# Two-layer transformer kernel: the first batch's query and key stacks moved head-half by head-half, its keys split on VectorE

## Chip, cores and metric

The kernel runs on one NeuronCore of a Trainium2 chip. The metric is the device time in microseconds (us) of the whole program, median of several executions. One execution was also profiled; all rows of the trace come from that one.

## The reference, cut to what matters

Layer 0 takes 16 batches of 512 tokens by 256 features and runs two attentions beside each other: one with 16 query heads of 64 features with a distance bias per head, and one with 16 heads of 16 features ("the small heads"), followed by a routed mixture of experts. Layer 1 is an attention with 16 small heads without a causal mask, and a gated feed-forward stage. The change is in the small-head attention of both layers:

```python
q, k, v = split(x @ w_qkv)                  # 16 heads of 16 features
q, k = rope(q), rope(k)                     # pairs (a, b) -> (a cos - b sin, b cos + a sin)
scores = einsum('bhqd,bhkd->bhqk', q, k) / sqrt(16)
out = softmax(scores) @ v
```

All of it is float32 in the reference.

## The kernel before

**Split and stacked operands.** A score matmul contracts over only 16 features. The kernel writes each float32 query and key as a sum of three bfloat16 parts, high, mid and low, and lays copies of them on 96 of the 128 partitions: queries in the order `QUERY = "hhhmml"`, keys in the order `KEY = "hmlhmh"`, 16 rows per letter. One bfloat16 matmul over 96 rows then gives the sum of the six products. These laid-out tiles are `qs` and `ks`, of shape [128, 16 heads, 512 tokens]; layer 0 has one of each, layer 1 two, used in turn. In the trace layer 1's key tiles are `next_ks`.

**From the projection to the stack.** For each batch `c` four projections (`fill_qk(c, k)`: k = 0, 1 queries, k = 2, 3 keys; the two of a side hold the first and second element of each rotated pair) land in PSUM on 128 rows. VectorE (DVE) multiplies them by cosine and sine (`products`). GpSimd (POOL) forms the rotated values (`rotate`), ScalarE (ACT) copies them to bfloat16 (`high`), POOL subtracts (`rest`), ACT copies again (`mid`), POOL subtracts again (`low`). The parts lie in `parts[k]`, one row per (feature, head). The queue of the sync engine (SP) moves them: `stack` issues, for one side and one part, one DMA for each of two `e`, from 128 rows of `parts` to 8 rows of `qs` or `ks` with 16 heads each; `again` copies rows already laid down to the rows of the other slots. A batch needs 12 DMAs of `stack` (128 KB each) and 5 of `again` (four of 256 KB and one of 512 KB). In layer 0 both sides' products use the tile `arena`, so the keys' products wait for the low part of the queries; in layer 1 each side has its own tiles.

**Order of work.** Every engine's program is written out by hand as a loop over steps `n`; batch `f = n // FRAME` is in attention while batch `c = f + 1` is prepared, and `r` is the step within the batch. Step f = -1 therefore prepares batch 0 with no attention beside it. In layer 0 a batch is 128 steps (64 for the small heads, 64 for the large ones), in layer 1 it is 64. `scores(u)` is unit u of the small heads: unit u takes one head and one block of 128 queries; heads 0 to 7 are units 0 to 31 of a batch. The first unit of a batch waits until all DMAs of its stacks have landed (semaphore `stacked`). `row_max` on DVE reads a unit's scores, and PE's third unit waits for the first row maximum.

**What else stands around the start.** In layer 0 DVE and ACT also make a bias table per head during f = -1 (`decays`, `make_bias`) and ACT's queue stores it to HBM (`keep`, 8 DMAs of 512 KB). SP issues the load of batch 1's input, `x[1]` (L1705), behind batch 0's last stack DMA, and DVE's program has batch 1's `statistics` (L1042) ahead of the first `row_max` (L946). In layer 1 the input of batch 1 is loaded ahead of the stacks. There ACT's program has batch 1's first `high` (L2097) at step 11 of batch 0, and that copy overwrites `parts`, so it waits until the previous batch's stacks have landed.

Lines of the profile: `stack` L1610 and L2285, `again` L1618 and L2293, `scores` L607 and L1803, `high` L1340 and L2097 (layer 0 and layer 1).

Of the kernel before, what the change touches and what calls it, by code (L numbers as in the profile page):

```python
# [374 lines left out]
def layer0(nc, a, x1_d, xf_d, bias_d, K):  # L375

    ctx = ExitStack()
    with ctx:
# [18 lines left out]
        ROUNDS, TOP_BIT = 15, 28  # L397
        SEARCH = FRAME * (B - 1) + 106
# [77 lines left out]
        def bias_of(h):  # L476
# [21 lines left out]
            sem(n) for n in ("rot_ready", "high_done", "rest_ready", "mid_done", "low_done", "stacked"))  # L498
        s.xp_ready, s.ssq2, s.mean_sq2, s.pow2, s.xf_ready, s.xf_stored = (sem(n) for n in ("xp_ready", "ssq2", "mean_sq2", "pow2", "xf_ready", "xf_stored"))
# [17 lines left out]
        def there(c):  # L517
            return 0 <= c < B

# [76 lines left out]
        with nc.Block() as block:  # L596
            @block.tensor
            def _(pe):

                def scores(u):  # L600
                    b, g, qt, i = at(u)
                    h, w, to = g * H + i, (qt + 1) * P, S[u % 2]
                    if u % UNITS == 0:
                        pe.wait_ge(s.stacked, 16 * STACKS * (b + 1))
                        wait(pe, s.g_max, UNITS * b)
                    wait(pe, s.max_ready, u - 1)
                    nc.tensor.matmul(to[:, 0:w], qs[0:96, h, qt * P:(qt + 1) * P], ks[0:96, h, 0:w], start=True, stop=True).then_inc(s.scores_ready, 1)  # L607
# [315 lines left out]
            def _(dve):  # L923
# [57 lines left out]
                def rope(b, m, e):  # L981
                    key = ("rope", b, m, e)
                    w = work[(1, 0, 1, 1, 0)[m]]
                    if e == 0:
                        if m == 0 and b > 0:
                            dve.wait_ge(s.g_max, UNITS * b)
                        if m == 1:
                            dve.wait_ge(s.low_done, 4 * (b + 1))
                            wait(dve, s.placed[4], 64 * b)
# [4 lines left out]
                        if m == 4:  # L994
                            if there(b + 1):
                                dve.wait_ge(s.low_done, 4 * (b + 2))
# [6 lines left out]
                def products(c, k):  # L1003
# [7 lines left out]
                    nc.vector.tensor_tensor(arena[:, e, :], W.bank(key)[:, :], cos[:, :], ALU.mult)  # L1011
                    nc.vector.tensor_tensor(arena[:, 3 - e, :], W.bank(key)[:, :], sin[:, :], ALU.mult).then_inc(W.emptied(key)[0], 1)
# [48 lines left out]
                def scale_rms(c, t):  # L1061
                    if t == 0:
                        dve.wait_ge(s.pow_rms, c + 1)
                        if c > 0:
                            dve.wait_ge(s.stacked, 16 * STACKS * c)
# [86 lines left out]
                for n in range(FIRST, LAST):  # L1152
# [59 lines left out]
                    if there(c):  # L1212
# [7 lines left out]
                        if r in (63, 66):  # L1220
                            products(c, 2 + (r - 63) // 3)
                    if c == 0 and r == 0:
# [21 lines left out]
            def _(act):  # L1244
# [89 lines left out]
                def high(c, k):  # L1334
                    act.wait_ge(s.rot_ready, 4 * c + k + 1)
                    if k == 0:
                        for half in range(NC):
                            act.wait_ge(s.w_ready, W.count(("xrT", c, half)))
                        wait(act, s.stacked, 16 * STACKS * c)
                    nc.scalar.copy(parts[k][:, 0, :], arena[:, k % 2, :]).then_inc(s.high_done, 1)  # L1340

                def mid(c, k):
                    act.wait_ge(s.rest_ready, 4 * c + k + 1)
                    nc.scalar.copy(parts[k][:, 1, :], arena[:, 2 + k % 2, :]).then_inc(s.mid_done, 1)
# [24 lines left out]
                for n in range(FIRST, LAST):  # L1369
# [48 lines left out]
                    if c == 0:  # L1418
# [6 lines left out]
                        if r == 52:  # L1425
                            keep(3, 6)
                        if r == 77:
# [8 lines left out]
            def _(pool):  # L1436
# [61 lines left out]
                def set_search(i):  # L1498
                    if i == 0:
                        pool.wait_ge(s.stacked, 16 * STACKS * B)  # L1500
# [46 lines left out]
                for n in range(FIRST, LAST):  # L1547
# [36 lines left out]
                    if there(c):  # L1584
# [9 lines left out]
                        if r in (66, 67):  # L1594
                            rotate(c, 1, r - 66)
                        if r in (73, 74):
                            rest(c, 1, r - 73)
                        if r in (78, 80):
# [3 lines left out]
            def _(sp):  # L1602

                def stack(c, side, part):
                    done = (s.high_done, s.mid_done, s.low_done)[part]
                    to, order = ((qs, QUERY), (ks, KEY))[side]
                    for e in range(2):
                        sp.wait_ge(done, 4 * c + 2 * side + e + 1)
                        row = DS * order.index("hml"[part]) + DS // 2 * e
                        sp.dma_start(to[row:row + DS // 2, :, :], parts[2 * side + e][:, part, :]).then_inc(s.stacked if part == 2 else s.first[side][part], 16)  # L1610

                def again(c, side, part, slot, slots):
                    to, order = ((qs, QUERY), (ks, KEY))[side]
                    at = order.index("hml"[part])
                    assert order[at:at + slots] == order[slot:slot + slots]
                    for k in range(slots):
                        sp.wait_ge(s.first[side][part + k], 32 * (c + 1))
                    sp.dma_start(to[DS * slot:DS * (slot + slots), :, :], to[DS * at:DS * (at + slots), :, :]).then_inc(s.stacked, 16)  # L1618
# [24 lines left out]
                for f in range(-1, B + 1):  # L1643
# [22 lines left out]
                    if there(c):  # L1666
# [7 lines left out]
                    if there(c):  # L1674
# [4 lines left out]
                    if there(c):  # L1679
# [6 lines left out]
                    if there(c):  # L1686
# [3 lines left out]
                    if there(c):  # L1690
# [4 lines left out]
                    if there(c):  # L1695
# [7 lines left out]
                    if f == -1:  # L1703
                        sp.wait_ge(s.ln, LN_STEPS)
# [10 lines left out]
def layer1(nc, a, x1_d, out_d, K, L):  # L1715

    ctx = ExitStack()
    with ctx:
# [54 lines left out]
        s.stacked = [sem("stacked0"), sem("stacked1")]  # L1773
        s.first = [[sem(f"first_{side}_{part}") for part in "hm"] for side in "qk"]
# [11 lines left out]

        def there(c):
            return 0 <= c < B

# [3 lines left out]
        with nc.Block() as block:  # L1793
            @block.tensor
            def _(pe):

                def scores(n):
                    b, g, qt, i = at(n)
                    h = g * H + i
                    if n % UNITS == 0:  # L1800
                        pe.wait_ge(s.stacked[b % 2], 16 * STACKS * (b // 2 + 1))
# [158 lines left out]
            def _(dve):  # L1960
# [6 lines left out]
                def products(c, k):  # L1967
                    a2, e = divmod(k, 2)
                    w = turned[a2]
                    if k == 0:  # L1970
                        wait(dve, s.low_done, 4 * c)
# [3 lines left out]
                    nc.vector.tensor_tensor(w[3 - e][:, :], W.bank(key)[:, :], sin[:, :], ALU.mult).then_inc(W.emptied(key)[0], 1)  # L1975

# [58 lines left out]
                for n in range(FIRST, LAST):  # L2035
# [16 lines left out]
                    if there(c):  # L2052
# [6 lines left out]
                        if r == 14:  # L2059
                            products(c, 3)  # L2060
                        if r in (21, 23):
# [16 lines left out]
            def _(act):  # L2078
# [14 lines left out]
                def high(c, k):  # L2093
                    act.wait_ge(s.rot_ready, 4 * c + k + 1)
                    if k == 0 and c > 0:
                        act.wait_ge(s.stacked[(c - 1) % 2], 16 * STACKS * ((c - 1) // 2 + 1))
                    nc.scalar.copy(parts[k][:, 0, :], turned[k // 2][k % 2][:, :]).then_inc(s.high_done, 1)  # L2097

                def mid(c, k):
                    act.wait_ge(s.rest_ready, 4 * c + k + 1)  # L2100
# [67 lines left out]
            def _(pool):  # L2168
# [65 lines left out]
                for n in range(FIRST, LAST):  # L2234
# [12 lines left out]
                    if there(c):  # L2247
# [4 lines left out]
                        if r == 17:  # L2252
# [3 lines left out]
                        if r == 23:  # L2256
                            rest(c, 1)
                        if r == 27:
# [14 lines left out]
            def _(sp):  # L2273
# [5 lines left out]
                def stack(c, part, side):  # L2279
                    done = (s.high_done, s.mid_done, s.low_done)[part]  # L2280
                    to, order = ((qs, QUERY), (ks, KEY))[side]
                    for e in range(2):
                        sp.wait_ge(done, 4 * c + 2 * side + e + 1)
                        row = DS * order.index("hml"[part]) + DS // 2 * e
                        sp.dma_start(to[c % 2][row:row + DS // 2, :, :], parts[2 * side + e][:, part, :]).then_inc(s.stacked[c % 2] if part == 2 else s.first[side][part], 16)  # L2285

                def again(c, side, part, slot, slots):
                    to, order = ((qs, QUERY), (ks, KEY))[side]
                    at = order.index("hml"[part])
                    assert order[at:at + slots] == order[slot:slot + slots]  # L2290
                    for k in range(slots):
                        sp.wait_ge(s.first[side][part + k], 32 * (c + 1))
                    sp.dma_start(to[c % 2][DS * slot:DS * (slot + slots), :, :], to[c % 2][DS * at:DS * (at + slots), :, :]).then_inc(s.stacked[c % 2], 16)  # L2293
# [7 lines left out]
                for f in range(-1, B + 1):  # L2301
# [3 lines left out]
                    if there(c):  # L2305
# [75 lines left out]
def rotary_tables():  # L2381
# [12 lines left out]
    for n, freq in (("0", f(1.0) / np.power(f(10000.0), np.arange(half0, dtype=f) / f(half0))),  # L2394
# [3 lines left out]
        ang = np.tile(np.repeat(ang, 2, axis=0), (2, 1)) if n == "0" else np.repeat(ang, HS, axis=0)  # L2398
# [5 lines left out]
def pairs_apart(w, interleaved):  # L2404
# [4 lines left out]
    if interleaved:  # L2409
        qk = qk.reshape(D, 2, HS, DS // 2, 2).transpose(0, 1, 4, 3, 2)  # L2410
    else:
        qk = qk.reshape(D, 2, HS, 2, DS // 2).transpose(0, 1, 3, 4, 2)
# [65 lines left out]
```

## Time and profile before

| | |
|---|---|
| device time, median of 3 runs | 4307.74 us (4303.22 to 4311.44) |
| device time of the profiled execution | 4295.71 us |
| its span in the trace | 4293.7 us |
| PE busy | 3886.7 us, 91% |
| DVE, ACT, POOL busy | 71%, 60%, 57% |
| a batch of layer 1, steady | 77 us |
| start of the first scores of layer 0 and of layer 1 | 83.42 us and 3065.37 us from the span's start |

Times in rows are microseconds from the start of the span. The 2 us between the span and the device time lie outside the traced instructions and are not touched by the change.

### The profile page before, as it was taken

Reading aid. Unit: us, or ns where it says so; the run is one execution under the profiler, and the core shown is the slowest. Engines: PE = TensorE matmul, PEld = TensorE weight load, DVE = VectorE, ACT = ScalarE, POOL = GpSimd, SP = SyncE. Lnnn points to the kernel's source line nnn. Section 1 sums busy time; section 2 is a strip of 40 time slices with the busy share of each in tenths; the row PEclk is TensorE's granted clock in tenths of the full one; section 3 lists DMA queues with packets and bytes.
Section 4 is the critical chain, followed back from the end, with each engine's and each line's share of the span. In section 5 each row is a group of like instructions: output and inputs, shape, how many; then the busy total and the mean of one; then the engine's idle time right before and its main releaser. Section 6 shows DMA issues by size and latency. Waiting matters only on the chain. (4 is left out here: it accounts for less than half of the span.)

```text
span 4293.7 us, 104555 instructions
## 1 busy us (share of the span) xinstructions
PE 3886.7 (91%) x37020; PEld 2545.1 (59%) x37020; DVE 3031.7 (71%) x8812; ACT 2584.6 (60%) x6210; POOL 2458.6 (57%) x3902
## 2 busy tenths in 40 slices
PE   3999999999999999999999999758699999999998
PEld 1565656655656556655565566445466666666666
DVE  4676776776777767767767676772577878778776
ACT  2656556556566566565565565402477777777776
POOL 3657557566576575575665665566445455454552
PEclk8999999999999999999999999879899999999999
DMA  5323334334243243343342432124423324333230
GB/s 129 73 77 89 79 75 94 77 88 94 60 104 79 70 93 79 73 89 80 85 94 65 99 80 78 37 66 94 71 49 56 61 48 64 55 53 63 47 57 24
DMA packets 168162, 316.53 MB, mean 74 GB/s; under 512 B 21536, under 2 KB 111968, under 8 KB 162528
## 3 DMA queue, kind: packets, MB, share of 16 engines
q1 hardware_dynamic: 162528, 300.42, 33.3%
q0 software_dynamic: 3968, 5.25, 0.7%
q8 instruction: 301, 4.93, 0.5%
q10 hardware_dynamic: 1152, 4.19, 0.3%
q14 instruction: 213, 1.74, 0.2%
HBM read 126.43 MB, written 32.36 MB: 37 GB/s over the span
## 5 line engine op out<-in xcount | busy, mean ns | idle before, releaser
L1457 POOL TENSOR_SCALAR l_prob_wo<-l_prob_wo,l_recip_g 128x384 f32<-128x384 f32 (+3 forms) x768 | 927.5, 1218 | 293.3 <-DVE l_recip_g L965 289.3
L1964 DVE TENSOR_REDUCE l_neg_max<-l_bank 128x1 f32<-128x512 f32 x1024 | 680.8, 684 | 259.2 <-PE l_bank L1803 257.3
L2090 ACT ACTIVATE l_pts<-l_bank 128x512 f32<-128x512 f32 x1024 | 593.3, 597 | 296.1 <-PE l_bank L1818 287.3
L1279 ACT ACTIVATE l_prob_wo<-l_prob_wo,l_neg_max_g 128x128 f32<-128x128 f32 (+3 forms) x1024 | 571.1, 559 | 321.3 <-DVE l_neg_max_g L959 315.6
L946 DVE CUSTOM_DVE_ANT_0 l_bank<-l_bank,l_mask 128x128 f32<-128x128 f32 (+3 forms) x1024 | 501.1, 500 | 319.6 <-PE l_bank L607 311.5
L1271 ACT ACTIVATE l_pts<-l_bank 128x128 f32<-128x128 f32 (+3 forms) x1024 | 437.8, 437 | 416.5 <-PE l_bank L625 400.3
L959 DVE CUSTOM_DVE_ANT_0 l_prob_wo<-l_bank,l_bias 128x128 f32<-128x128 f32 (+3 forms) x1024 | 475.9, 483 | 279.3 <-PE l_bank L658 257.4
L669 PE MATMUL l_bank<-ident,l_prob_wo 128*128 128x128 f32 x2560 | 431.6, 284 | 81.2 <-POOL l_prob_wo L1457 36.0
L669 PEld LDWEIGHTS l_bank<-ident,l_prob_wo 128*128 128x128 f32 x2560 | 292.9, 142 | 315.1 <-issue 181.7
L1803 PE MATMUL l_bank<-next_ks,l_qs 96*128 96x512 bf16 x1024 | 393.5, 385 | 46.5 <-DVE l_neg_max L1964 23.1
L1818 PEld LDWEIGHTS l_bank<-l_qs,next_ks 128*128 128x128 bf16 x4096 | 303.5, 97 | 181.3 <-ACT l_pts L2090 30.6
L1818 PE MATMUL l_bank<-l_qs,next_ks 128*128 128x128 bf16 x4096 | 395.4, 218 | 0.9 <-ACT l_pts L2090 0.7
L658 PE MATMUL l_bank<-l_kT,l_qT 64*128 64x128 f32 (+3 forms) x2048 | 360.6, 466 | 18.8 <-DVE l_neg_max_g L959 16.0
L2178 POOL CAST next_max_parts<-l_neg_max 128x4 bf16<-128x4 f32 x256 | 71.1, 278 | 513.8 <-DVE l_neg_max L1964 513.8
L607 PE MATMUL l_bank<-l_ks,l_qs 96*128 96x128 bf16 (+3 forms) x1024 | 307.4, 305 | 56.1 <-DVE l_neg_max L946 43.8
L686 PE MATMUL l_bank<-l_pts,l_v 128*64 128x256 f32 (+1 forms) x3072 | 341.2, 358 | 1.8
L700 PE MATMUL l_bank<-l_xnT,l_w 128*128 128x512 f32 x640 | 340.9, 616 | 0.8 <-DVE l_arena L1001 0.8
L1445 POOL CAST l_max_parts<-l_neg_max 128x4 bf16<-128x4 f32 x256 | 49.5, 193 | 490.4 <-DVE l_neg_max L946 490.1
L624 PE MATMUL l_bank<-l_qs,l_ks 128*128 128x128 bf16 x2560 | 309.7, 220 | 21.9 <-ACT l_pts L1271 20.7
L624 PEld LDWEIGHTS l_bank<-l_qs,l_ks 128*128 128x128 bf16 x2560 | 197.4, 98 | 157.4 <-ACT l_pts L1271 61.8
L1289 ACT COPY l_pts<-l_bank 128x128 f32<-128x128 f32 (+3 forms) x512 | 211.9, 414 | 121.3 <-PE l_bank L669 119.2
L1832 PE MATMUL l_bank<-l_pts,next_vpad 128*32 128x128 f32 x8192 | 276.7, 275 | 4.0 <-ACT l_pts L2090 1.0
(264 smaller groups left out, 8143.1 us busy)
## 6 DMA issues: line engine op xcount, KB each, us to landing
l_bias<-bias SPq DMA_DIRECT2D x128, 512.0 KB, 4.5
l_qs<-parts SPq DMA_DIRECT2D x192, 128.0 KB
l_qs<-l_qs SPq DMA_DIRECT2D x96, 256.0 KB
l_x<-in_x SPq DMA_DIRECT2D x32, 512.0 KB, 4.7
l_kT<-l_bias SPq DMA_DIRECT2D x128, 128.0 KB, 3.3
l_qT<-l_arena SPq DMA_DIRECT2D x128, 128.0 KB, 3.0
l_qT<-l_bias SPq DMA_DIRECT2D x128, 128.0 KB, 3.0
l_prob_wo<-in_Wo SPq DMA_DIRECT2D x15, 1024.0 KB, 4.8
```

The costliest lines, as they stand in the source:

```text
L624: m = nc.tensor.matmul(to[:, j * P:(j + 1) * P], ks[:, h, j * P:(j + 1) * P], qs[:, h, qt * P:(qt + 1) * P], start=True, stop=j < qt)
L658: nc.tensor.matmul(G4[(v + i) % 4][:, 0:w], qT[half, g, qt * P:(qt + 1) * P], kT[half, g // 2, 0:w], start=True, stop=True).then_inc(s.g_s ...
L669: m = nc.tensor.transpose(PT[i][:, j * P:(j + 1) * P], prob[qt][:, i, j * P:(j + 1) * P], ident[:, :])
L946: nc.vector.tensor_tensor_reduce(S[u % 2][:, 0:w], S[u % 2][:, 0:w], mask[:, T - w:T], -1.0, 3.0e38, ALU.add, ALU.min, neg_max[:, k:k + 1] ...
L959: nc.vector.tensor_tensor_reduce(prob[qt][:, i, :], G4[v % 4][:, 0:w], bias[:, g % 2, i, T - w:T], -1.0 / ROOT, 3.0e38, ALU.add, ALU.min, ...
L1271: nc.scalar.activation(pts[:, q % 2, i, 0:w, :], TB[u % 2][:, 0:w * P].rearrange("p (j q) -> p j q", j=w), ACT.Exp, scale=DS ** -0.5).then ...
L1279: nc.scalar.activation(prob[qt][:, i, :], prob[qt][:, i, :], ACT.Exp, bias=neg_max_g[:, k:k + 1], scale=-1.0, accum_out=sums_g[:, k:k + 1] ...
L1457: nc.gpsimd.tensor_scalar(prob[qt][:, i, :], prob[qt][:, i, :], recip_g[:, k:k + 1], None, ALU.mult).then_inc(s.g_scaled, 1)
L1803: nc.tensor.matmul(S[n % SB][:, :], qs[b % 2][0:96, h, qt * P:(qt + 1) * P], ks[b % 2][0:96, h, :], start=True, stop=True).then_inc(s.scor ...
L1818: m = nc.tensor.matmul(TB[u % 2][:, j * P:(j + 1) * P], ks[b % 2][:, h, j * P:(j + 1) * P], qs[b % 2][:, h, qt * P:(qt + 1) * P], start=Tr ...
L1964: nc.vector.tensor_reduce(neg_max[:, n % (2 * UNITS):n % (2 * UNITS) + 1], S[n % SB][:, :], AX.X, ALU.max, negate=True).then_inc(s.max_rea ...
L2090: nc.scalar.activation(pts[:, q % 2, u % H, :, :], TB[u % 2][:, :].rearrange("p (j q) -> p j q", j=NT), ACT.Exp, scale=DS ** -0.5).then_in ...
```

## The change

1. **Halves.** The rows of a projection are reordered on the host (`pairs_apart`, `rotary_tables`) so that heads 0 to 7 are partitions 0 to 63 and heads 8 to 15 are 64 to 127. `stack` now issues two DMAs of 64 rows where it issued one of 128, for every batch of both layers: 24 instead of 12.
2. **The first batch in two rounds.** A function `begin` issues for batch 0 all of heads 0 to 7 (12 `stack`, 5 `again`), then all of heads 8 to 15 (another 17); its `again`s are halved too. The first score waits for the first round (`begun`), unit 32 for the second. The load of `x[1]` in layer 0 stays behind all of it.
3. **The first batch's keys on DVE.** For batch 0 only, `rotate`, `rest` and `low` of the keys are DVE instructions right behind the products; in layer 0 they use the tile `work[1]`, so they no longer wait for the queries' low part. Two of layer 0's three `make_bias` groups and two of three `keep` groups move behind them.

```diff
+def begin():
+    for half in range(2):
+        for part in range(3):
+            stack(0, 0, part, (half,))
+        for part in range(2):
+            stack(0, 1, part, (half,))
+        again(0, 0, 0, 1, 1, half)
+        again(0, 0, 0, 2, 1, half)
+        again(0, 0, 1, 4, 1, half)
+        stack(0, 1, 2, (half,))
+        again(0, 1, 0, 3, 2, half)
+        again(0, 1, 0, 5, 1, half)
...
 def stack(c, side, part, halves=(0, 1)):
...
-    sp.dma_start(to[row:row + DS // 2, :, :], parts[2 * side + e][:, part, :])
+    for half in halves:
+        sp.dma_start(to[row:row + DS // 2, 8 * half:8 * half + 8, :], parts[k][64 * half:64 * half + 64, part, :])
...
 def scores(u):
-    if u % UNITS == 0:
-        pe.wait_ge(s.stacked, 16 * STACKS * (b + 1))
+    if u == 0:
+        pe.wait_ge(s.begun, 16 * BEGUN)
+    if u == UNITS // 2:
+        pe.wait_ge(*all_stacked(0))
+    if u % UNITS == 0 and u > 0:
+        pe.wait_ge(*all_stacked(b))
...
 def products(c, k):
-    if k == 2:
-        dve.wait_ge(s.low_done, 4 * c + 2)
+    if k == 2 and c > 0:
+        dve.wait_ge(*lowered(c, 1))
+    w = work[1] if c == 0 and a2 == 1 else arena
...
+def rotate_first_key():
+    w = work[1]
+    for e in range(2):
+        dve.wait_ge(*W.emptied(("qk", 0, 2 + e)))
+    for half in range(2):
+        nc.vector.tensor_tensor(w[:, half, :], w[:, half, :], w[:, 2 + half, :], (ALU.subtract, ALU.add)[half]).then_inc(s.key_rot, 1)
+
+def rest_first_key(e):
+    ...
+def low_first_key(e):
+    ...
...
-if r == 40:
+if r == 72:
     make_bias(6, 12)
-if r == 67:
+if r == 73:
     make_bias(12, 16)
...
 if f == -1:
+    begin()
     sp.wait_ge(s.ln, LN_STEPS)
     sp.dma_start(x[:, :, :], a["x"][1])
...
 # layer 1
 def high(c, k):
-    act.wait_ge(s.rot_ready, 4 * c + k + 1)
+    act.wait_ge(*rotated(c, k))
     if k == 0 and c > 0:
-        act.wait_ge(s.stacked[(c - 1) % 2], 16 * STACKS * ((c - 1) // 2 + 1))
+        act.wait_ge(*all_stacked(c - 1))
```

## Rows read from the trace of the kernel before

**Rows 1.** The page: span and the busiest engine.

```profile
span 4293.7 us, 104555 instructions
PE 3886.7 (91%) x37020; PEld 2545.1 (59%) x37020; DVE 3031.7 (71%) x8812; ACT 2584.6 (60%) x6210; POOL 2458.6 (57%) x3902
```

**Rows 2.** Waits at 50 to 92 us: waiter, releaser, total, times, longest.

```profile
DVE l_stats L1042 <- DMA l_x<-in_x: 21.4, 1, 21.4
...
PE l_bank L607 <- DMA l_ks<-l_ks: 12.2, 1, 12.2
```

**Rows 3.** The chain that ended last, layer 1's start: start, duration, what.

```profile
3044.11 12.18 DMA next_ks<-parts
...
3056.99 8.34 DMA next_ks<-next_ks
3065.37 1.03 PE l_bank L1803 x2
```

**Rows 4.** Timeline of SP's queue, layer 0's start: start, duration, issues.

```profile
43.23 6.54 SPq L1610 DMA_DIRECT2D l_qs<-parts  x6
...
58.52 7.42 SPq L1610 DMA_DIRECT2D l_ks<-parts  x6
76.13 1.21 SPq L1618 DMA_DIRECT2D l_ks<-l_ks  x2
77.38 1.82 SPq L1705 DMA_DIRECT2D l_x<-in_x  x1
```

**Rows 5.** Windows: engines' busy time, then PEclk, DMA share of 16 engines, GB/s.

```profile
3046.00:3056.00 10.00, 2.27 (x14) 1.65 (x12) 1.60 (x3) 2.03 (x3) 5.02 (x4) 0.79 0.57 65
3056.00:3065.00 9.00, 0.00 (x0) 0.00 (x0) 0.00 (x0) 0.00 (x0) 0.00 (x0) 0.50 0.95 133
...
58.00:72.00 14.00, 5.91 (x19) 3.74 (x18) 5.17 (x4) 4.69 (x8) 7.29 (x5) 0.74 0.74 228
```

**Rows 6.** Timeline of layer 0's start: start, duration, instructions, idle before.

```profile
39.60 3.60 PE L754 MATMUL l_bank<-l_projT,l_w_qkv 128*128 128x512 f32 x8
...
46.50 2.62 POOL L1476 TENSOR_TENSOR parts<-l_arena,parts 128x512 bf16<-128x512 f32 x2
...
50.26 2.73 DVE L940 SCALAR_TENSOR_TENSOR l_outT<-l_pts,l_pol,l_outT 128x512 f32<-128x512 f32 x4
...
56.75 6.42 DVE L940 SCALAR_TENSOR_TENSOR l_outT<-l_pts,l_pol,l_outT 128x512 f32<-128x512 f32 x4
...
62.59 2.71 POOL L1476 TENSOR_TENSOR parts<-l_arena,parts 128x512 bf16<-128x512 f32 x2
...
84.54 1.41 DVE L1042 BATCH_NORM_STATS2 l_stats<-l_x 128x6 f32<-128x256 f32 x4 [21.36 <-DMA l_x<-in_x]
...
89.00 0.29 DVE L946 CUSTOM_DVE_ANT_0 l_bank<-l_bank,l_mask 128x128 f32<-128x128 f32 x1
```

**Rows 7.** Timeline of layer 1's start.

```profile
3025.77 9.88 SPq L2285 DMA_DIRECT2D l_qs<-parts  x6
...
3027.02 5.87 DVE L1979 SCALAR_TENSOR_TENSOR l_mixT<-next_xnT,next_mu,l_prevT 128x512 f32<-128x512 f32 x4
...
3037.19 2.26 POOL L2203 TENSOR_TENSOR parts<-l_turned,parts 128x512 bf16<-128x512 f32 x2
...
3038.78 7.26 SPq L2285 DMA_DIRECT2D next_ks<-parts  x6
...
3048.09 0.63 PE L1841 MATMUL l_bank<-ident,l_xn 128*128 128x128 f32 x4 [0.44 <-DVE l_gate L2007]
```

**Rows 8.** Timeline of ACT, batch 1's first high part in layer 1.

```profile
3078.33 0.61 ACT L2097 CAST parts<-l_turned 128x512 bf16<-128x512 f32 x1
```

**Rows 9.** Timeline of SP's queue in a steady batch of layer 0.

```profile
1043.17 2.59 SPq L1610 DMA_DIRECT2D l_ks<-parts  x4
1053.84 0.33 SPq L1640 DMA_DIRECT2D l_bias<-bias  x1
```

More of the change, by code:

```diff
@@ L1602, in _, with stack, again @@
             def _(sp):
-                def stack(c, side, part):
-                    done = (s.high_done, s.mid_done, s.low_done)[part]
+                def stack(c, side, part, halves=(0, 1)):
                     to, order = ((qs, QUERY), (ks, KEY))[side]
                     for e in range(2):
-                        sp.wait_ge(done, 4 * c + 2 * side + e + 1)
+                        k = 2 * side + e
+                        sp.wait_ge(*((s.high_done, 4 * c + k + 1), (s.mid_done, 4 * c + k + 1), lowered(c, k))[part])
                         row = DS * order.index("hml"[part]) + DS // 2 * e
-                        sp.dma_start(to[row:row + DS // 2, :, :], parts[2 * side + e][:, part, :]).then_inc(s.stacked if part == 2 else s.first[side][part], 16)
-                def again(c, side, part, slot, slots):
+                        for half in halves:
+                            early = c == 0 and half == 0
+                            landed = (s.begun if early else s.stacked) if part == 2 else (s.first_begun if early else s.first)[side][part]
+                            sp.dma_start(to[row:row + DS // 2, 8 * half:8 * half + 8, :], parts[k][64 * half:64 * half + 64, part, :]).then_inc(landed, 16)
+                def again(c, side, part, slot, slots, half=None):
                     to, order = ((qs, QUERY), (ks, KEY))[side]
@@ L1673, in _ @@
                         load_bias(f, 2)
-                    if there(c):
+                    if there(c) and c > 0:
                         stack(c, 0, 1)
@@ L1689, in _ @@
                         load_bias(f, 5)
[L1690 removed]
+                    if there(c) and c > 0:
                         stack(c, 1, 1)
@@ L2277, in load_x, with stack, again @@
                     sp.dma_start(x[c % 2][:, :, :], x1_d[c * T:(c + 1) * T, :].rearrange("(t p) d -> p t d", p=P)).then_inc(s.x_loaded[c % 2], 16)
-                def stack(c, part, side):
-                    done = (s.high_done, s.mid_done, s.low_done)[part]
+                def stack(c, part, side, halves=(0, 1)):
                     to, order = ((qs, QUERY), (ks, KEY))[side]
                     for e in range(2):
-                        sp.wait_ge(done, 4 * c + 2 * side + e + 1)
+                        k = 2 * side + e
+                        sp.wait_ge(*((s.high_done, 4 * c + k + 1), (s.mid_done, 4 * c + k + 1), lowered(c, k))[part])
                         row = DS * order.index("hml"[part]) + DS // 2 * e
-                        sp.dma_start(to[c % 2][row:row + DS // 2, :, :], parts[2 * side + e][:, part, :]).then_inc(s.stacked[c % 2] if part == 2 else s.first[side][part], 16)
-                def again(c, side, part, slot, slots):
+                        for half in halves:
+                            early = c == 0 and half == 0
+                            landed = (s.begun if early else s.stacked[c % 2]) if part == 2 else (s.first_begun if early else s.first)[side][part]
+                            sp.dma_start(to[c % 2][row:row + DS // 2, 8 * half:8 * half + 8, :], parts[k][64 * half:64 * half + 64, part, :]).then_inc(landed, 16)
+                def again(c, side, part, slot, slots, half=None):
                     to, order = ((qs, QUERY), (ks, KEY))[side]
```

180 lines of the change are left out of this document (142 added, 38 removed).

## The prediction, made before the changed kernel was run

> **What bounds the kernel now.** I read the page first, then the waits around each layer's start, the chain that ended last, SP's queue, and the share of the DMA engines by windows. PE is busy 91% of the span [rows 1]; once a layer runs, PE sets the pace, and the change takes nothing from PE. So it can pay only where PE stands still: at the start of each layer, before the first scores.
>
> In layer 0, PE waits 12.2 us for `ks` to be laid down, but DVE waits 21.4 us for `x[1]` [rows 2]. These end at different places: the scores start at 83.42 us, `x[1]` lands at 84.54, and the first `row_max` runs at 89.00, behind batch 1's statistics [rows 6]. PE's third unit needs that row maximum. **The wait that ends last in layer 0 is for `x[1]`, not for the stacks.** In layer 1 `x[1]` is there long before; the chain runs through 12.18 us of key stacks and 8.34 us of their copies straight into the first scores at 3065.37 [rows 3]. There the stacks decide.
>
> **What a stack costs.** While only key stacks move, the DMA share is 0.57 of 16 engines, about nine of them, at 65 GB/s [rows 5]. A 128 KB DMA (131,072 bytes) thus takes 2.02 us, on a bit over half of the engines, and the next queues behind it on the same ones. While the copies move, the share is 0.95 at 133 GB/s: 1.57 MB of `again` take 11.8 us. A batch's stacks are 12 x 2.02 + 11.8 = 36.0 us of transfer. From the first issue at 3025.77 [rows 7] to the scores at 3065.37 [rows 3] are 39.6 us: 36.0 of transfer and 3.6 of first issue and last landing. So the transfer is saturated end to end; neither POOL nor the order of parts limits it.
>
> **The change, part by part.**
>
> *Keys on DVE.* In layer 0 PE has finished the four projections at 43.20 [rows 6]. Four products, and then six DVE instructions on SBUF tiles, follow. Such an instruction takes 0.68 us where POOL is quiet (2.73 / 4) and up to 1.60 where POOL works (6.42 / 4) [rows 6]. I take 1.1 each, between the two, since POOL is at the queries until 49.12 (46.50 + 2.62). With ACT's four copies of 0.6 us between them the keys' low parts are ready at about 51.5 instead of 65.30 (62.59 + 2.71). In layer 1 the same work starts at 3027.02, where `mix` stood, and ends at about 3034 instead of 3039.45 [rows 7]. Since the transfer is saturated, this is worth nothing by itself; its worth is that the key halves are there when round one asks for them.
>
> The Trainium skill, "SBUF — State Buffer", section "Who interferes with whom", says that VectorE and GpSimd share a port pair under an exclusive lock. The rows agree: the same form of instruction took 0.68 and 1.60 us.
>
> *Displaced work.* In layer 0 two groups of `make_bias` move behind the keys: 10 heads, on each one `tensor_scalar` and one two-tensor instruction, at most 20 x 0.68 = 13.6 us, done by 66. Nothing on DVE comes next until `x[1]` at 84.54, and that idle time of 21.4 us [rows 2] is the cover. Without it the 13.6 us would be on the path. The bias stores follow later: five of 512 KB at 228 GB/s [rows 5] take 11.5 us, so they end by 78, ahead of the first `row_max`, and `place_query`, which needs them, comes after that. In layer 1 `mix` starts 7 us later but with POOL quiet costs 4 x 0.68 = 2.7 instead of 5.87 us [rows 7], so PE's last preparation, at 3048.7 before, moves to 3049 to 3053.
>
> *Round one.* Half of the transfer, 18.0 us, and 3.6 around it, with about 0.7 lost at the front, where a query half takes 1.0 us to move but POOL delivers one only every 1.1 to 1.3 us (2.26 / 2, 2.62 / 2 [rows 6, 7]), so that the engines run dry between them: `begun` lands at 3025.77 + 22.3 = 3048. Layer 1's first scores then start at about 3050, when both preparation and `begun` allow, 15 us earlier.
>
> *What is late next.* That gain is not kept. Batch 1's first `high` sits on ACT's queue at step 11, and it waits until **both** rounds of batch 0 have landed, as it overwrites `parts`. Before, it ran at 3078.33 [rows 8], 12.96 us after the first scores; that wait was long over. Now ACT gets there at 3050 + 13 = 3063, and round two lands no earlier than one whole transfer after the first issue: 3065.4 + 0.7 for the dry front + 0.5 for more DMAs = 3066.6. Behind `high` on ACT stand the exponentials of all units, for them wait PE's value matmuls and the next turned scores; PE stops with it. So layer 1 is shifted by 3078.3 - 3066.6 = **11.7 us** and every later batch carries the shift to the end. This wait costs 3 to 4 us of the 15.
>
> *Layer 0.* `begun` lands near 65, but DVE's first `row_max` still stands behind `x[1]`, which SP issues after 34 stack DMAs instead of 17. SP's issues cost 0.61 each (1.21 / 2 [rows 4]): 34 x 0.61 = 20.7 us, hidden in 36 us of transfer. `x[1]` queues behind all of it on the same engines: the same bytes, plus 1.0 us at the dry front (a half takes 1.0 us but comes 1.3 after the last) plus 0.5 for more DMAs. I take +1.5 us for `x[1]`, and so for all of layer 0.
>
> *Batches 1 to 15.* Twelve more issues a batch, 7.3 us of SP. The tightest place is the four key stacks ahead of a bias load: 2.59 us from 1043.17, becoming 5.2 and ending at 1048.4, with the bias load's own time at 1053.84 [rows 9]. Hidden in both layers. Bytes and engines are unchanged.
>
> **A page against it.** The Trainium skill, "DMA: Bandwidth & Descriptors", section "Rules for kernel authors", says of two transfers to disjoint partition halves "Don't bother", because they serialize, and that small transfers pay mostly overhead; the section "Anatomy of one DMA" gives a fixed cost of about 2 us per DMA. Taken as a cost in series, 17 more DMAs would add 34 us at each layer's start. The rows contradict the series: 0.57 of 16 engines busy leaves no gap between stacks.
>
> **Bounds of the unknown: what one more DMA costs on the engines.** Below: nothing, from the share of 0.57. Above: half of a stack's 2.02 us, so that a half costs as much as a whole. I take 0.03 us, near the lower end, as the share is a direct reading; times 17 that is the 0.5 above.
>
> **Sum.** Against the profiled execution: 4295.7 - 11.7 + 1.5 = 4285.5. That execution lies 12.0 us under the median of the three, 4307.7, whose spread is 8.2. Against the median: 4307.7 - 10.2 = **4297.5**, 0.24% less. I call a change under 0.2% (8.6 us) none, about what a measurement of this kernel can tell; the forecast stands just outside.
>
> **Rivals.**
> - *Small DMAs cost more (slower).* With d us per additional DMA on the busy engines, each layer's second round lands 17d later, so the total is -12.2 + 1.0 + 34d, or -11.2 + 34d. It is zero at d = 0.33 and over +8.6 from d = 0.58; at the upper bound d = 1.0 it is +23, 4331. For it: nothing in the trace has stacks so small. Against it: the share of 0.57. Chance 9%.
> - *Under 0.2%.* d between 0.08 and 0.5, or PE's preparation of layer 1 is at 3053 or later and the restart is slow: -3 to -8 us, about 4302. `mix`, `relu` and the squares pass through four engines, and each hands on its delay. Chance 28%.
> - *More than forecast.* Round two lands as early as ACT asks for it, so layer 1 keeps all 15 us, and layer 0 pays nothing: 4307.7 - 15.4 = 4292. For it: layer 1's halves come from 64 rows only, and might move faster. If the halves moved much faster, `x[1]` would come earlier in layer 0 too and the sum could reach -25, 4283. Against it: every byte goes to the same 8 rows. Chance 13%.
> - *The bias stores.* At 58 to 72 us they share the engines with the stacks, 0.74 busy, 228 GB/s [rows 5]. They now collide with round one instead of the queries' copies. It moves `begun`, which nobody waits for, so nothing: it is inside the forecast.
>
> **How the numbers follow.** Forecast 50% (own range 4294 to 4301), under 0.2% by the second rival 28%, more 13%, slower 9%. A fifth of the forecast's own case lies within 0.2%. Faster: 0.40 + 0.13 + 0.02 = 0.55. Slower by over 0.2% from the first rival with d above 0.58: 0.07. Same: the rest, 0.38. The range leaves out the far end of both outer cases: 4288 to 4311.
>
> **What would show it.** First L1803 at about 3050 plus layer 0's shift of 1.5; an ACT wait of 3 to 4 us ending in a DMA ahead of L2097 at 3067; L1042 of batch 1 at 85 to 87 in layer 0 with L607 waiting at about 65; the later batches as long as before. It is wrong if L946 starts before 84, if the DMA share in the stacks' time drops under 0.5 (gaps), or if L2097 finds its buffer free.

## The result and the profile after

The changed kernel takes 4278.48 us (median of 4, 4276.76 to 4281.18); the kernel before took 4305.88 beside it (median of 4, 4303.22 to 4311.44). These medians are 27.4 us apart; the ratio, 0.9948 with a 95% interval of 0.9934 to 0.9962, stands for 22 us, with 16 to 28 in the interval. The kernel is faster, as forecast, but by more: 4278.5 lies 9.5 us under the low end of the range. The two profiled executions are 16.5 us apart (4295.71 and 4279.19) where the working had 10.2.

The page of the changed kernel: PE's work is what it was, so the time came out of gaps [rows 1].

```profile
span 4277.1 us, 104960 instructions
PE 3890.3 (91%) x37020; PEld 2548.5 (60%) x37020; DVE 3029.5 (71%) x8824; ACT 2582.6 (60%) x6210; POOL 2442.8 (57%) x3890
```

**Layer 1's start.** SP's queue in the changed kernel (start, duration, issues):

```profile
3024.13 6.55 SPq L2420 DMA_DIRECT2D l_qs<-parts  x6
3030.73 2.59 SPq L2420 DMA_DIRECT2D next_ks<-parts  x4
...
3054.09 1.21 SPq L2432 DMA_DIRECT2D next_ks<-next_ks  x2
3055.34 0.58 SPq L2409 DMA_DIRECT2D l_x<-x  x1
```

PE and ACT in the same stretch (in brackets the idle time before, and what ended it):

```profile
3048.48 0.63 PE L1945 MATMUL l_bank<-ident,l_xn 128*128 128x128 f32 x4 [0.44 <-DVE l_gate L2130]
3048.94 0.60 PE L1907 MATMUL l_bank<-next_ks,l_qs 96*128 96x512 bf16 x2
...
3060.32 0.60 ACT L2220 ACTIVATE l_pts<-l_bank 128x512 f32<-128x512 f32 x1
3060.82 0.61 ACT L2229 CAST parts<-l_turned 128x512 bf16<-128x512 f32 x1
```

The first scores (L1907) come 24.8 us after the first issue, 39.6 before [rows 3, 7], and straight behind PE's last preparation. The forecast had 24.2. But batch 1's first `high` (L2229) comes 36.7 us after the first issue and **waits for nothing**; before it came 52.6 after [rows 7, 8]. The forecast had it blocked until 40.8. The first six query stacks took SP 6.55 us, where they took 9.88 [rows 7]. From layer 1's first load of `x` to the end of the span it is 1273.85 us, before 1288.8: 15.0 less instead of 11.7.

**Layer 0's start.** SP and DVE of the changed kernel:

```profile
51.06 3.00 SPq L1670 DMA_DIRECT2D l_ks<-parts  x4
...
76.47 0.57 SPq L1783 DMA_DIRECT2D l_x<-in_x  x1
```

```profile
52.08 0.69 DVE L1060 TENSOR_TENSOR parts<-l_bias,parts 128x512 bf16<-128x512 f32 x1 [0.56 <-ACT parts L1401]
...
60.26 2.74 DVE L965 SCALAR_TENSOR_TENSOR l_outT<-l_pts,l_pol,l_outT 128x512 f32<-128x512 f32 x4
...
81.28 1.41 DVE L1090 BATCH_NORM_STATS2 l_stats<-l_x 128x6 f32<-128x256 f32 x4 [18.28 <-DMA l_x<-in_x]
...
85.74 0.29 DVE L971 CUSTOM_DVE_ANT_0 l_bank<-l_bank,l_mask 128x128 f32<-128x128 f32 x1
```

`x[1]` is still what the layer waits for, 18.3 us, but it comes 3.26 us earlier than before [rows 6], not 1.5 later. The keys' low parts were ready at 52.8 (forecast 51.5), and the last bias tables at 63.00 (L965). The batches of layer 0 behind it last about 168 us, as before.

How far one execution can be trusted here: in the six profiled executions whose layer 0 is that of the kernel before, the statistics of batch 1 start at 84.2 to 85.3 us; in the two with the change's layer 0 they start at 81.28 and 80.63.

### The profile page after: what moved, and what is told of

Same layout as the page of the kernel before. It is cut to its first block and busy times, and to the rows that moved or that the text cites. A ratio compares the mean times of both kernels' runs of the same rounds, so it can differ in the third digit from the quotient of the medians.

```text
span 4277.1 us, 104960 instructions
## 1 busy us (share of the span) xinstructions
PE 3890.3 (91%) x37020; PEld 2548.5 (60%) x37020; DVE 3029.5 (71%) x8824; ACT 2582.6 (60%) x6210; POOL 2442.8 (57%) x3890
## 5 line engine op out<-in xcount | busy, mean ns | idle before, releaser
L1907 PE MATMUL l_bank<-next_ks,l_qs 96*128 96x512 bf16 x1024 | 393.2, 384 | 29.6 <-DVE l_neg_max L2068 23.0
L1922 PEld LDWEIGHTS l_bank<-l_qs,next_ks 128*128 128x128 bf16 x4096 | 303.7, 97 | 181.1 <-ACT l_pts L2220 30.6
```

What stands on the lines that cost most here:

```text
L1907: nc.tensor.matmul(S[n % SB][:, :], qs[b % 2][0:96, h, qt * P:(qt + 1) * P], ks[b % 2][0:96, h, :], start=True, stop=True).then_inc(s.scor ...
L1922: m = nc.tensor.matmul(TB[u % 2][:, j * P:(j + 1) * P], ks[b % 2][:, h, j * P:(j + 1) * P], qs[b % 2][:, h, qt * P:(qt + 1) * P], start=Tr ...
```

## Experiments

The last six kernels below were executed once each, and what is said of them is read from that profile. For layer 1 its own time is compared (its first load of `x` to the end of the span), since the stage between the layers moves by a few us from run to run. It is 1288.8 before and 1273.9 in the change. Four executions whose layer 1 is that of the kernel before have own times of 1286.8 to 1288.8, and 38.7 to 39.6 us from the first issue to the first scores; four whose layer 1 is the change's have 1271.3 to 1273.9. So differences of 1 to 2 us between single executions say little.

**Layer 1 alone.** Layer 0's function is the one of before, layer 1's that of the change. From the edit, against the kernel before:

```diff
 # layer 1
-                    if n % UNITS == 0:
-                        pe.wait_ge(s.stacked[b % 2], 16 * STACKS * (b // 2 + 1))
+                    if n == 0:
+                        pe.wait_ge(s.begun, 16 * BEGUN)
...
```

> Layer 0 as before, layer 1 changed. If the gain comes from layer 1's start (first scores right behind PE's own preparation, and batch 1's first high part on ScalarE finding its buffer free), 15 to 16 us less than the kernel before, and first scores some 16 us earlier than before. If instead the blind sum held (that copy blocked until the second round has landed), 11.7 us less. If the two layers shared the gain evenly, 8 to 10 us less.

4287.72 us (median of 11), ratio 0.996 [0.9942, 0.9978]. Layer 1's own time is 1273.9, 14.9 less. The whole of layer 1's gain is there without layer 0's part. ACT's `high` waited 0.55 us only, 37.3 us after the first issue (SP, then ACT):

```profile
3033.85 6.55 SPq L2342 DMA_DIRECT2D l_qs<-parts  x6
3071.19 0.62 ACT L2151 CAST parts<-l_turned 128x512 bf16<-128x512 f32 x1 [0.55 <-issue]
```

**Layer 0 alone.** Layer 1's function is the one of before. From the edit, against the change:

```diff
 # layer 1
-                    if n == 0:
-                        pe.wait_ge(s.begun, 16 * BEGUN)
...
+                    if n % UNITS == 0:
+                        pe.wait_ge(s.stacked[b % 2], 16 * STACKS * (b // 2 + 1))
```

> Layer 0 changed, layer 1 as before. The first row_max of layer 0 at 85.7 us instead of 89.0, and 2 to 5 us less in all. The blind sum had 1.5 us more. If more than 8 us come from here, layer 1 was not the main source.

4300.03 us (median of 12), ratio 0.9985 [0.997, 1.0]. The statistics of batch 1 start at 80.63 and the first `row_max` at 85.08, 3.9 earlier than before [rows 6]. A small gain, not a loss, though the interval reaches 1.0. The two ratios multiply to 0.9945, close to the change's 0.9948.

**x[1] ahead of the stacks.** The whole change, and SP loads `x[1]` first.

```diff
 if f == -1:
-    begin()
     sp.wait_ge(s.ln, LN_STEPS)
     sp.dma_start(x[:, :, :], a["x"][1]).then_inc(s.x_loaded, 16)
+    begin()
```

> The changed kernel with layer 0's load of x[1] issued ahead of all stack DMAs. If x[1] is what the first row_max waits for, it now runs right behind the first scores, at about 74 us, and the whole is 11 to 13 us faster than the changed kernel. If the stacks or PE's preparation decided, nothing moves (within 2 us of the changed kernel).

4268.74 us (median of 6), ratio 0.9909 [0.9887, 0.993]. The statistics run at 62.36 without a wait and the first `row_max` at 74.32, 11.4 us before the change's. So `x[1]` was what ended last in layer 0. The whole gained less than the 11 to 13 us expected: the medians are 9.7 us apart, the two profiled spans 4.1; the last section shows where this execution lost time later. What is late next is PE's preparation: its matmuls L789 wait 19.8 us for ACT's copy L1413, and that copy stood behind the bias stores on ACT's queue.

**The same, with two groups of bias stores later.** ACT's `keep(3, 6)` and `keep(6, 8)` go to the end of the step.

```diff
-if r == 78:
+if r == 126:
     keep(3, 6)
-if r == 80:
+if r == 127:
     keep(6, 8)
```

> As e3_x1_first, and ScalarE issues the last five bias stores behind its copies of batch 0's values and transposed input. If those stores on ScalarE's queue were what kept PE's preparation until 73 us, first scores come with the first round at about 63 to 65 us and another 8 to 10 us are won against e3_x1_first. If the late stores then hold up the first place_query, part of it is lost later in batch 0.

4268.34 us (median of 6), ratio 0.9899 [0.9876, 0.9921]: the fastest version run, though not told apart from the one above. PE's first scores now wait for the stacks, and the scores start 10.2 us before the change's. This is PE in this kernel:

```profile
63.03 0.39 PE L632 MATMUL l_bank<-l_ks,l_qs 96*128 96x128 bf16 x2 [3.27 <-DMA l_ks<-l_ks]
...
67.93 0.29 PE L632 MATMUL l_bank<-l_ks,l_qs 96*128 96x128 bf16 x1 [2.69 <-DVE l_neg_max L971]
```

The first `row_max` is at 67.53, 18.2 us earlier than in the change, yet the span is 9.6 us shorter only. The start came as expected, the 8 to 10 us of whole time against the kernel above did not: 0.4 us between the medians, 5.5 between the profiled spans. It was not lost in batch 0, at whose end SP issues a load of `x` at 205.37, where the change has 222.72. Two batches, the 7th and the 13th, last 172.9 and 173.7 us (first scores to first scores) where the change has 167.6 and 168.8; the last section comes back to them.

**Only the halves.** Layer 1 alone; 24 DMAs of 64 rows where 12 of 128 stood, everything else as before.

```diff
-sp.dma_start(to[c % 2][row:row + DS // 2, :, :], parts[2 * side + e][:, part, :])
+for half in range(2):
+    sp.dma_start(to[c % 2][row:row + DS // 2, 8 * half:8 * half + 8, :], parts[2 * side + e][64 * half:64 * half + 64, part, :])
```

> Layer 0 as before. In layer 1 only the size of the stack DMAs changes: 24 of 64 KB, the order and the whole copies as before, keys on GpSimd. Before, 39.6 us lie between the first issue and the first scores. If small DMAs move bytes faster, 35 to 36 us. If each costs 0.03 us more (the blind sum), 40. If they cost as the slower rival had it, 43 or more.

SP's first stacks and PE's first scores in this kernel:

```profile
3033.45 10.75 SPq L2286 DMA_DIRECT2D l_qs<-parts  x12
...
3073.79 1.04 PE L1803 MATMUL l_bank<-next_ks,l_qs 96*128 96x512 bf16 x2 [17.36 <-DMA next_ks<-next_ks]
```

Own time 1291.3; first issue to scores 40.3 us, where the layer 1 of before has 38.7 to 39.6. Twelve more DMAs cost 0.7 to 1.6 us, 0.06 to 0.14 each. That is two to five times the forecast's 0.03, but far from the 0.33 at which the rival "small DMAs cost more" would have eaten the gain; it is out. Halves by themselves move nothing sooner.

**Only the order.** Layer 1 alone; whole DMAs, but the keys' high and middle stacks ahead of the queries' copies.

```diff
 for part in range(3):
     stack(c, part, 0)
+if c == 0:
+    for part in range(2):
+        stack(c, part, 1)
 again(c, 0, 0, 1, 1)
```

> Layer 0 as before. In layer 1 only the order of batch 0's DMAs changes: whole DMAs of 128 KB, the keys' high and mid stacks ahead of the queries' copies. If half of each copy (its share on the engines that no stack uses) can run beside the key stacks, 36 to 38 us from first issue to first scores instead of 39.6. If order is worth nothing, 39.6 within 0.5.

SP's first stacks and PE's first scores in this kernel:

```profile
3028.52 9.89 SPq L2285 DMA_DIRECT2D l_qs<-parts  x6
...
3069.53 1.04 PE L1803 MATMUL l_bank<-next_ks,l_qs 96*128 96x512 bf16 x2 [17.91 <-DMA next_ks<-next_ks]
```

Own time 1289.8; 41.0 us from first issue to scores. Both expectations missed: the order alone gives nothing, it rather costs 1.4 us, and why it costs is open.

**Rounds, but the keys split on POOL.** Layer 1 alone, as in the change except for the engine of `rotate_first_key`, `rest_first_key` and `low_first_key`. Against the change:

```diff
 def rotate_first_key():
...
-nc.vector.tensor_tensor(w[0][:, :], w[0][:, :], w[2][:, :], ALU.subtract).then_inc(s.key_rot, 1)
+nc.gpsimd.tensor_tensor(w[0][:, :], w[0][:, :], w[2][:, :], ALU.subtract).then_inc(s.key_rot, 1)
...
```

> Layer 0 as before. Layer 1 as changed, with the first batch's keys split on GpSimd. If the split on VectorE is worth nothing by itself, first scores within 1 us of the changed kernel's (24.8 us after the first issue). If round one needs it, first scores 2 to 4 us later, as the keys' low parts are ready 5 us later.

Own time 1278.0, 10.8 less than before and 4.1 more than the change. These are near the forecast's 11.7 and its blocked `high`, but the forecast was made for keys on DVE. PE and ACT in this kernel:

```profile
3056.80 0.60 PE L1829 MATMUL l_bank<-next_ks,l_qs 96*128 96x512 bf16 x2 [0.68 <-DMA next_ks<-next_ks]
```

```profile
3067.78 0.60 ACT L2118 ACTIVATE l_pts<-l_bank 128x512 f32<-128x512 f32 x1
3073.32 0.62 ACT L2127 CAST parts<-l_turned 128x512 bf16<-128x512 f32 x1 [4.95 <-issue]
```

The scores come 23.8 us after the first issue, within 1 us of the change's 24.8, so round one does not need the keys on DVE; by the expectation above that would have made the split on VectorE worth nothing. But `high` is blocked for 4.95 us, until 40.3 us after the first issue. The profile names no releaser; in the program the copy waits for batch 0's stacks, the DMA engines are busy until about 3073, and PE is busy 1.29 of the 4 us from 3069. SP and POOL of this kernel show why round two is late:

```profile
3033.01 9.90 SPq L2343 DMA_DIRECT2D l_qs<-parts  x6
```

```profile
3033.53 2.71 POOL L2227 TENSOR_TENSOR l_turned<-l_turned,parts 128x512 f32<-128x512 f32 x2
3036.21 1.72 POOL L2239 TENSOR_TENSOR l_turned<-l_turned 128x512 f32<-128x512 f32 x1
3037.89 1.71 POOL L2240 TENSOR_TENSOR l_turned<-l_turned 128x512 f32<-128x512 f32 x1
3039.56 2.71 POOL L2233 TENSOR_TENSOR parts<-l_turned,parts 128x512 bf16<-128x512 f32 x2
```

The **queries'** low part (L2233) stands behind the keys' two rotations (1.72 and 1.71 us) on POOL, and everything on SP's queue stands behind it. That is the 3.35 us by which the six query stacks take longer than in the change. The kernel before has the same order on POOL, and the same 9.88 us [rows 7].

The DMA windows, first of this kernel, then of the change (last two columns: share of the 16 engines, GB/s):

```profile
3033.00:3037.00 4.00, 2.62 (x13) 2.32 (x13) 3.94 (x5) 1.96 (x4) 4.00 (x4) 1.00 0.17 44
3037.00:3041.00 4.00, 2.96 (x11) 1.55 (x10) 4.00 (x5) 2.11 (x4) 4.00 (x3) 1.00 0.08 21
3041.00:3045.00 4.00, 1.83 (x4) 0.53 (x4) 1.23 (x7) 1.09 (x2) 4.00 (x5) 1.00 0.20 52
3045.00:3049.00 4.00, 3.21 (x8) 2.59 (x9) 1.26 (x2) 1.13 (x3) 4.00 (x5) 0.60 0.88 108
```

```profile
3024.00:3028.00 4.00, 2.62 (x12) 2.20 (x12) 3.62 (x4) 1.94 (x5) 4.00 (x4) 1.00 0.16 40
3028.00:3032.00 4.00, 1.25 (x6) 0.76 (x4) 2.71 (x4) 3.25 (x7) 2.05 (x2) 1.00 0.21 58
3032.00:3036.00 4.00, 1.98 (x3) 0.95 (x4) 4.00 (x9) 0.00 (x0) 0.00 (x0) 0.65 0.85 108
```

With the keys on POOL the transfer sits at 21 GB/s for 4 us; with the keys on DVE it reaches 108 GB/s four us sooner, 8 us after the windows' start instead of 12.

**One round.** Layer 1 alone, keys on DVE and halves, but the scores wait for all of batch 0, and both halves of each part are issued next to each other.

```diff
 if n == 0:
     pe.wait_ge(s.begun, 16 * BEGUN)
+    pe.wait_ge(*all_stacked(0))
...
 def begin():
-    for half in range(2):
-        for part in range(3):
-            stack(0, part, 0, (half,))
+    for part in range(3):
+        stack(0, part, 0)
...
```

> Layer 0 as before. Layer 1 as changed, but the first scores wait for both rounds, which are merged into one in the order of a round. All 24 stacks and 10 copies: if the whole transfer is shortened by order and size, first scores 35 to 36 us after the first issue; if by the split into rounds alone, 39 to 40.

SP's first stacks and PE's first scores in this kernel:

```profile
3031.85 7.96 SPq L2343 DMA_DIRECT2D l_qs<-parts  x12
...
3074.03 1.01 PE L1830 MATMUL l_bank<-next_ks,l_qs 96*128 96x512 bf16 x2 [17.17 <-DMA next_ks<-next_ks]
```

Own time 1291.6; 42.2 us from first issue to scores, later than either expectation and 2.6 later than before. Faster keys and halves give nothing without the rounds, though all twelve query stacks are issued within 7.96 us. What makes it slower than before is open; it has the early key stacks in common with the run on the order, and both are slow.

**Layer 0, keys split on POOL** (layer 1 as before): the same exchange of engines in layer 0, with the keys behind the queries' low part on POOL. The lines taken out stand in DVE's program, those added in POOL's.

```diff
-if c == 0 and r in (68, 69):
-    rest_first_key(r - 68)
...
+if c == 0 and r in (73, 74):
+    rest_first_key(r - 73)
```

> Layer 1 as before; layer 0 as in the change, except that the first batch's key split runs on POOL behind the queries', in the tile the change gave it. Theory (POOL set the pace of the first stacks; freeing it is what the change gains in layer 0): batch 1's statistics wait for x[1] until about 85.3, the first row_max comes at about 89.5, 0 to 1 us later than before and 4 us later than in the change. Rival (halves or rounds move the same bytes sooner, whoever splits the keys): statistics at about 81.3 and row_max at about 85.7, as in the change.

DVE of this kernel:

```profile
83.99 1.41 DVE L1071 BATCH_NORM_STATS2 l_stats<-l_x 128x6 f32<-128x256 f32 x4 [20.18 <-DMA l_x<-in_x]
```

That is 0.55 us before the kernel before and 2.7 after the change; `row_max` at 88.44. It is 1.3 us under the theory's 85.3 and 2.7 over the rival's 81.3. The six executions with the layer 0 of before lie between 84.2 and 85.3, so the 0.55 us under one of them is too little to be read; the most of layer 0's 3.3 us comes from the engine that splits the keys.

**Layer 0, part of the bias work where it was** (layer 1 as before).

```diff
-if r == 72:
+if r == 40:
     make_bias(6, 12)
...
-if r == 78:
+if r == 52:
     keep(3, 6)
```

> Layer 1 as before; layer 0 as in the change, except that make_bias of heads 6 to 11 and the second group of bias stores are back where they stood before. Theory (the place of the bias work matters only to PE's first scores, which is not the bound while x[1] is late): the first row_max stays within 1 us of the change's 85.7. Rival (layer 0's 3.3 us come from bias stores moved out of the stacks' way or into it): row_max moves by 2 us or more, to about 88 or to about 83.

DVE and SP of this kernel:

```profile
84.08 1.40 DVE L1090 BATCH_NORM_STATS2 l_stats<-l_x 128x6 f32<-128x256 f32 x4 [19.97 <-DMA l_x<-in_x]
```

```profile
57.17 2.71 SPq L1670 DMA_DIRECT2D l_ks<-parts  x4
```

The expectation missed: `row_max` is at 88.52, 2.8 us later than the change's, not within 1. The rival's number holds; what carries it shows in the rows. With `make_bias` ahead of the keys' split on DVE, the key stacks are issued at 57.17 instead of 51.06, and `x[1]` is late behind them. Whether the earlier stores add something is not told apart here.

## Why the prediction was wrong in its size

**The step that failed** is the floor under round two in layer 1: "round two lands no earlier than one whole transfer after the first issue". With the 0.7 us of the dry front and the 0.5 for more DMAs it stood at 40.8 us after the first issue. In the change `high` ran 36.7 us after it and did not wait; with layer 1 alone it ran at 37.3, behind a wait of 0.55 us. So the term was 3.5 to 4.1 us too large, and that is the gap between the 11.7 us forecast for layer 1 and the 15.0 measured. The floor rested on "the transfer is saturated end to end; neither POOL nor the order of parts limits it", and held the transfer of 36.0 us for the same in two rounds.

Where the time went shows at SP's last two copies (start, duration, issues): first the kernel before, then layer 1 alone, then rounds with the keys on POOL.

```profile
3056.37 1.21 SPq L2293 DMA_DIRECT2D next_ks<-next_ks  x2
```

```profile
3064.26 1.21 SPq L2354 DMA_DIRECT2D next_ks<-next_ks  x2
```

```profile
3066.46 1.21 SPq L2355 DMA_DIRECT2D next_ks<-next_ks  x2
```

| | last copies issued, us after the first issue | from there until the consumer ran |
|---|---|---|
| before | 30.6 | 9.0 |
| layer 1 alone | 30.4 | 6.9 |
| the change | 30.0 | 6.7 or less |
| rounds, keys on POOL | 33.5 | 6.9 |
| halves only | 30.9 | 9.4 |
| order only | 25.6 | 15.5 |
| one round | 25.5 | 16.7 |

Two things come together. In rounds only half of the keys' copies are left at the end (384 instead of 768 KB), and the end takes 2.1 us less; that the one causes the other is inferred from these rows, as no run has only this changed, and how the copies queue is not told by the last two rows, where they are issued first and land last. And with the keys on DVE the copies are issued as early as before, though there are more DMAs; with the keys on POOL they come 3.0 to 3.5 us later, which is the 3.35 us for which the queries' low part stands behind the keys' rotations. For whole stacks this hold-up is hidden: SP takes 9.88 us to issue six of them, which is less than the 12.1 us that they take to move (6 x 2.02). A half stack has half the bytes, and the run with halves only shows hardly more time for two of them than for a whole one; so six of them move in about 6 us (an estimate), and POOL paces the front.

So "worth nothing by itself" of the keys on DVE holds in one round (42.2 us, no gain) and fails in two: there it is worth 3.0 to 3.6 us of round two's landing and 4.1 us of layer 1's own time, and 2.7 us in layer 0. The 0.7 us for the dry front was not the error: six query halves took 6.55 us to issue, near the 6.0 us that they take to move. That the kernel with the keys on POOL lands at 40.3, next to the forecast's 40.8, is chance: a shorter end and a longer front, neither in the forecast, cancel there.

Step by step:

- *PE cannot gain, only its gaps.* Right: the same 37020 matmuls, 3890 us.
- *In layer 0 the wait that ends last is for x[1].* Right. Moving that one load up takes 11.4 us off the first `row_max`.
- *Layer 0 +1.5 us.* Wrong sign: 3.3 us earlier. It too took the transfer for saturated whatever the producers do. `x[1]` queues behind the stacks, and those were done sooner. Keys back on POOL, or behind the bias work, took back 2.7 and 2.8 of it.
- *Scores of layer 0 early but useless.* They started at 73.23, not near 65. The expected wait of PE for the row maximum was there (9.9 us at the longest), but PE's own preparation was held up too, by ACT's copy behind the moved stores (L1308, 59.29 to 66.16). I had priced those stores on the DMA engines only, and not what stands behind them on ACT. The last of them wait, in turn, for the bias tables that moved behind the keys on DVE, the last of which are done at 63.00 (L965 above). It cost nothing while `x[1]` was later still.
- *Round one lands 22.3 us in, scores at about 3050.* The scores came 24.8 us after the first issue against 24.2, and did not wait for round one. Its landing shows only with the keys on POOL, where the scores wait for it until 23.8.
- *ACT's `high` blocked 3 to 4 us.* The mechanism exists, as the kernel with the keys on POOL shows (4.95 us), but the change does not reach it.
- *0.03 us per additional DMA.* Too small, 0.06 to 0.14, but of little weight: 1.0 to 2.4 us for 17, by this estimate, instead of 0.5. The Trainium skill, "DMA: Bandwidth & Descriptors", section "Rules for kernel authors", says "Don't bother" of two transfers to disjoint partition halves. The run with halves only agrees with it: 0.7 us or more lost, nothing gained. What pays is that a consumer waits for one half of them. The 2 us of fixed cost that the prediction takes from the same page stand there for DMAs that GpSimd issues; the stacks here are issued by SP.
- *Rival "more than forecast".* It is what came true, by its first condition (round two is there when ACT asks), but I put it down to halves moving faster, which the run with halves only excludes. It also held layer 0 at nothing, or gaining by the same faster halves.
- *Rival "under 0.2%".* Its band of -3 to -8 us does not go with its condition: with d up to 0.5 the sum reaches +5.8.
- *Steady batches unchanged.* Right.

The remainder between the two own times: 15.0 in layer 1 and 3.3 in layer 0 make 18.3, the spans differ by 16.6. Layer 1 began only 1.6 us earlier: from the last load of `x` in layer 0 to the first in layer 1 it is 381.7 us before and 384.4 in the change, and 377.6 with `x[1]` first, though the code of that stage is the same.

## What to carry to other kernels

A DMA share read where everything has been issued says what the engines can do there, not what paces the stretch before it. Read the front of a transfer at the queue that issues it: which producer does each issue wait for, and what stands ahead of that producer's instruction on its engine. A hold-up of the producer that is hidden behind whole transfers can show when they are halved. Splitting a transfer pays through the wait that is split with it, and after each such gain ask which load or copy is behind the moved work; here one load issued a few lines earlier took another 11.4 us off layer 0's start.

## What the runs showed of the hardware

**TensorE's clock drops in the middle of steady work.** In the kernel with `x[1]` first the 7th batch lasts 173.4 us. Its windows (the third column from the right is the granted clock):

```profile
1220.00:1225.00 5.00, 4.90 (x44) 3.29 (x40) 2.14 (x12) 4.42 (x15) 4.30 (x4) 1.00 0.69 171
1225.00:1230.00 5.00, 2.45 (x15) 0.98 (x12) 2.21 (x8) 0.96 (x3) 1.95 (x2) 0.99 0.40 143
1230.00:1235.00 5.00, 5.00 (x25) 4.72 (x23) 3.68 (x15) 3.40 (x9) 2.33 (x2) 0.50 0.00 0
1235.00:1240.00 5.00, 5.00 (x26) 2.83 (x26) 1.42 (x11) 1.47 (x5) 0.05 (x2) 0.50 0.00 0
```

PE was busy for only 2.45 of 5 us at the turn of a batch; then the clock was 0.50, the lower of its two levels (1.2 of 2.4 GHz), for ten us with PE busy throughout. The batch took 5.9 us longer than the same batch of the change. It happened at about the same places in both kernels with `x[1]` first, near 1230 and 2240 us; in the profiled executions of the kernel before and of the change no window of 20 us between 160 and 2720 us is below 0.97, while nearly all of the other profiles have one to five that are. Executions of one kernel differ in the same direction, which does not show that this is all of their spread: the kernel before ran from 4293.98 us at a mean granted clock of 0.976 to 4323.00 at 0.972, the fastest version from 4253.69 at 0.982 to 4269.93 at 0.977. What decides whether the turn of a batch tips it stays open; no run moved it by intent.

**The restart of layer 1.** The kernel before, from where its PE stands to its restart, and then the change after its first scores:

```profile
3050.00:3065.00 15.00, 0.00 (x0) 0.00 (x0) 0.00 (x0) 0.20 (x1) 1.40 (x2) 0.56 0.80 106
3065.00:3080.00 15.00, 13.30 (x45) 5.55 (x46) 12.07 (x20) 4.65 (x9) 5.84 (x15) 0.87 0.05 16
```

```profile
3048.00:3056.00 8.00, 6.72 (x23) 2.60 (x22) 6.88 (x12) 2.38 (x4) 4.57 (x7) 1.00 0.81 120
```

Before, the clock averaged 0.56 while PE stood, and 0.87 in the 15 us after. In the change PE works up to the first scores, and the clock is 1.00 in the 8 us from there. From the first scores to `high` it took 11.9 us instead of 12.96; in the three runs with late scores (halves only, order only, one round) 13.4 to 14.0.

**Nearly the same rate at a third of the share.** While only stacks of the first eight heads moved, it was 58 GB/s at a share of 0.21 in the change's windows above. In the same stage of the kernel before, whole stacks moved 59 at 0.57:

```profile
3029.00:3033.00 4.00, 3.59 (x13) 2.08 (x11) 4.00 (x4) 2.35 (x5) 4.00 (x3) 1.00 0.57 59
```

So the share of busy engines by itself does not give the rate. In both windows POOL feeds the queue part by part; whether halves could move faster if they were all there is not shown.
